# A recurrent layer on eight cores: the opening in two halves of the window, with 64 turns of the identity on TensorE ahead of it

## The chip, the cores and the metric

The kernel runs on one Trainium2 chip, on all eight cores at once. Each core has its own copy of the program and its own data; no core waits for another. The metric is the device time in microseconds (us) of the slowest core, from launch to end. One execution was taken with the hardware profiler; all rows below come from it, and unless a group says otherwise they are of core 7, the slowest one.

## The reference, cut to what matters

```python
xn = _layernorm(x)                                   # x: 1024 rows of 512
proj = xn @ in_proj_w.T                              # gate 8192 | hBC 10240 | dt 128 columns
hBC = silu(causal_conv1d(hBC, conv_w, K=4) + conv_b) # along the 1024 rows
dt = clip(softplus(dt + dt_bias), 0, 100)            # the step sizes, one for each row and head
A_dt = -exp(A_log) * dt                              # summed within and over chunks of 128 rows
Y = Y_diag + Y_off + hs * D                          # recurrence over chunks, from exp of those sums
out = group_rmsnorm(Y * silu(gate)) * norm_w @ out_proj_w.T
x = x + out * silu(ffn(xn))
```

The change concerns the first two lines, the `dt` part of `proj`, and the step sizes.

## The kernel before, in words

**Tiling.** Each core writes 128 of the 1024 rows. It sees a window of 1024 rows that ends with its own, so every core runs the same program. The window is eight row tiles `z` of 128 rows by 512 columns (256 KB each), held in `x_rows[z]` (parts of `u0`, `u1`, `th` and `x_dt`, two tiles to each name). TensorE turns each tile into a PSUM bank (`x_bank(z)`, four 128x128 turns against the identity `ident`). ScalarE copies the bank to `xn_hi` (fp32r) and VectorE writes the rest, bank minus `xn_hi`, to `xn_lo`. Every weight tile (128x512) is split in the same way: ScalarE makes `w_hi` (L515), GpSimd makes `w_lo` (L414). A product is three passes, lo by hi, hi by lo and hi by hi, of four matmuls each, and over the whole window it has two halves of 512 columns: 24 matmuls.

**Weights.** They come in a fixed order (`STREAM`), two tiles (512 KB) to a DMA, all on SyncE's queue. Three pairs of raw buffers hold them, so the DMA of pair q waits until the lows of pair q-3 are made. Before the change the order begins with `in` 0, `dt`, four tiles of the feed-forward gate (`ffg`), `in` 1, four tiles `ffu`, `c` 0 and `in` 2.

**Slots.** The main loop has 72 slots `s`. In slot s TensorE makes the projection of channel tile s, then turns tile s-2, then does one job for each of two more PSUM banks. ScalarE does the first tap of the convolution and the tanh, VectorE the three later taps (`later_taps`, L925) and the silu. Every engine's order is written out by hand, with semaphores between them.

**The opening.** SyncE issues the even x tiles and then weight pair 0, ScalarE the odd x tiles. VectorE takes the statistics of tiles 0 to 3 (L732), sums them up (L735, L737), does the same for tiles 4 to 7, and only then normalises tiles 3 to 7 (L745); ScalarE normalises tiles 0 to 2 in two steps each (L526, L530; `BY_ACT` = 3). GpSimd makes the reciprocal root (`pow`, L409), once for each half. TensorE turns all eight tiles (L1046). Then come the products: `in` 0 (24 matmuls), `dt` (24), `ffg` (12, a job of bank 0), and the eight turns of the step terms (L1097), which need ScalarE's copy of the `dt` product (L645).

**The step sizes.** VectorE adds the bias (L765), ScalarE takes the absolute value and the exponential (L545, L547), VectorE adds 1 (L769), ScalarE takes the logarithm (with a table load ahead of it, L551) and the inverse (L553), and VectorE ends the chain with five operations (L771 to L781) and `adt` (L784). On TensorE `steps_behind` waits in slot 2 for `adt` (L1106, L1108) and then for sums that GpSimd makes from it (L488, L1111, L1112). After that ScalarE's exponentials free the bank `flip`, TensorE turns tile 0 into it (L1204), and VectorE reads it (`cb_lo`, L813).

Of the kernel before, what the change touches and what calls it, by code (L numbers as in the profile page):

```python
# [23 lines left out]
F32 = mybir.dt.float32  # L24
# [36 lines left out]
BY_ACT = 3  # L61
# [61 lines left out]
def slot_weights(s):  # L123

    w = [("in", s)]
    if s == 0:
        w.append(("dt",))
    for b in range(2):
        kind, g, h = job(b, s) or ("", 0, 0)
        if kind == "c":  # L130
            w.append(("c", g))
        if kind in ("gate", "out"):
            w += [(kind, 2 * g + h, k) for k in range(4)]
        if kind in ("ffg", "ffu"):
            w += [(kind, g, k) for k in range(KT)]
    return w
# [42 lines left out]
def build_program():  # L179
# [15 lines left out]
    with ExitStack() as ctx:  # L195
# [143 lines left out]
        def x_bank(z):  # L339

            return (halves(proj[0], 0), halves(proj[0], 1), halves(proj[1], 0), halves(proj[1], 1), halves(flip, 0),
                    halves(flip, 1), bank[0][:, :], bank[1][:, :])[z]
# [22 lines left out]
        def _(sp):  # L365
            for z in range(0, ST, 2):
                sp.dma_start(x_rows[z], x[z * P:(z + 1) * P, :]).then_inc(x_in[z], 16)
# [11 lines left out]

            load_weights(0)  # L380
            sp.dma_start(rows[:, :, :].rearrange("p a h -> p (a h)"),
# [15 lines left out]
        def _(pool):  # L397
# [8 lines left out]
            for n2 in range(2):  # L406
# [15 lines left out]
            split_lows(slot_weights(0))  # L422
# [48 lines left out]
            for s in range(TILES):  # L471
# [11 lines left out]
                if s == SUMS - 1:  # L483
                    pool.wait_ge(pro_dve, 8)
# [24 lines left out]
        def _(act):  # L509
# [23 lines left out]
            for z in range(ST):  # L533
                act.wait_ge(x_t, z + 1)
                act.activation(xn_hi[:, :, z * P:(z + 1) * P], x_bank(z).rearrange("p (k e) -> p k e", k=KT),
                               ACT.Copy).then_inc(xh, 1)
            act.wait_ge(par_in, 80)
            act.activation(rows[:, 1, :], rows[:, 1, :], ACT.Exp).then_inc(pro_act, 1)
            for j in first_slot[1:]:
                split_high(j)  # L540

            def step_sizes():
# [5 lines left out]
                for w in slot_weights(2):  # L548
                    split_high(POS[w])
                act.wait_ge(pro_dve, 2)  # L550
                act.activation(dt, u_z, ACT.Ln).then_inc(pro_act, 1)  # L551
                act.wait_ge(pro_act, 4)
# [85 lines left out]
            for s in range(TILES):  # L638
                if s == 0:

                    act.wait_ge(params, 4)
                    first_tap(0)
                    split_high(POS[("in", 1)])
                    act.wait_ge(dt_mm, 1)
                    act.activation(e_z, proj[1][:, :], ACT.Copy).then_inc(dt_out, 1)  # L645
                    read_job(0, 1)
                    for w in slot_weights(1)[1:]:
                        split_high(POS[w])
                    step_sizes()
# [76 lines left out]
        def _(dve):  # L726

            for n2 in range(2):
                zs = slice(n2 * ST // 2, (n2 + 1) * ST // 2)
                for z in range(zs.start, zs.stop):  # L730
                    dve.wait_ge(x_in[z], 16)
                    dve.bn_stats(st6[:, z, :], x_rows[z]).then_inc(bn, 1)  # L732
                for z in range(zs.start, zs.stop):
# [3 lines left out]
                dve.tensor_scalar(var[:, zs], mv[:, zs, 1:2].rearrange("p t a -> p (t a)"), EPS, None, ALU.add).then_inc(var_eps, 1)  # L737
                if n2 == 0:
                    dve.tensor_scalar(neg_mean[:, :], mv[:, 0:BY_ACT, 0:1].rearrange("p t a -> p (t a)"), -1.0, None,
                                      ALU.mult).then_inc(mean_set, 1)  # L740
            dve.wait_ge(powed, 1)
            for z in range(BY_ACT, ST):
                if z == ST // 2:
                    dve.wait_ge(powed, 2)
                dve.tensor_scalar(x_rows[z], x_rows[z], mv[:, z, 0:1], rstd[:, z:z + 1],  # L745
                                  ALU.subtract, ALU.mult).then_inc(normed, 1)
            for z in range(ST):
                dve.wait_ge(xh, z + 1)
                cols = slice(z * P, (z + 1) * P)
                dve.tensor_tensor(xn_lo[:, :, cols], x_bank(z).rearrange("p (k e) -> p k e", k=KT),  # L750
                                  xn_hi[:, :, cols].bitcast(F32), ALU.subtract).then_inc(xl, 1)
# [10 lines left out]
            def step_sizes():  # L762
# [4 lines left out]
                read_job(0, 1)  # L767
                dve.wait_ge(pro_act, 3)
                dve.tensor_scalar(u_z, e_z, 1.0, None, ALU.add).then_inc(pro_dve, 1)  # L769
                dve.wait_ge(pro_dve, 2)  # L770
                dve.scalar_tensor_tensor(out=e_z, in0=u_z, scalar=-1.0, in1=e_z, op0=ALU.add,  # L771
                                         op1=ALU.subtract).then_inc(pro_dve, 1)
                dve.wait_ge(pro_act, 4)
                dve.scalar_tensor_tensor(out=z_dt, in0=z_dt, scalar=0.0, in1=dt, op0=ALU.max, op1=ALU.add).then_inc(pro_dve, 1)
                dve.wait_ge(pro_act, 5)
                dve.wait_ge(pro_dve, 3)
                dve.tensor_tensor(e_z, e_z, inv, ALU.mult).then_inc(pro_dve, 1)
                dve.wait_ge(pro_dve, 5)
                dve.tensor_tensor(z_dt, z_dt, e_z, ALU.subtract).then_inc(pro_dve, 1)
                dve.wait_ge(pro_dve, 6)  # L780
                dve.tensor_scalar(dt, z_dt, 0.0, DT_MAX, ALU.max, ALU.min).then_inc(pro_dve, 1)  # L781
                dve.wait_ge(pro_dve, 7)
# [168 lines left out]
            for s in range(TILES):  # L951
                if s == 0:
                    later_taps(1)
# [83 lines left out]
        def _(pe):  # L1037
            mm = nc.tensor.matmul
            pe.wait_ge(consts, 1)
            for z in range(ST):  # L1040
                if z < BY_ACT:
                    pe.wait_ge(scaled, z + 1)
                else:
                    pe.wait_ge(normed, z + 1 - BY_ACT)
                for k in range(KT):
                    last = pe.transpose(x_bank(z)[:, k * P:(k + 1) * P], x_rows[z][:, k * P:(k + 1) * P], ident[:, :])  # L1046
                last.then_inc(x_t, 1)
# [254 lines left out]
```

## Time and profile before

| | us |
|---|---|
| median of three runs | 757.33 |
| lowest and highest of them | 755.31, 759.8 |
| time of the profiled execution | 755.44 |
| span of its slowest core (7), first to last instruction | 753.4 |
| span of its fastest core (6) | 749.0 |

About 2 us of the time lie outside the span of the slowest core. A row of the time-ordered view gives the start, the duration of the merged piece, the engine, the line of the kernel, the operation, what it writes and reads, how many instructions are merged, and in brackets the idle time of that engine before it and who ended it. PE is TensorE, DVE is VectorE, ACT is ScalarE, POOL is GpSimd, SPq is the queue of SyncE.

### The profile page before, as it was taken

The numbers are of one execution on the slowest core, as the hardware profiler recorded it, in microseconds if no ns is written. First come the engines' busy times: TensorE is split into PE (matmuls) and PEld (weight loads), VectorE is DVE, ScalarE is ACT, GpSimd is POOL, SyncE is SP. The second block draws the span as 40 slices with busy tenths as digits, with TensorE's granted clock in tenths as the row PEclk, the third lists the DMA queues.
The fourth block names the chain that finished last, engine by engine and source line by source line (L and its number), as shares of the span: only waits on it lengthen the run. The fifth ranks groups of instructions, "written<-read, shape, count | busy, mean of one in ns | idle before, by whom it ended". The sixth has DMA issues, their size and how long they took to land.

```text
span 753.4 us, 12981 instructions; the slowest of 8 cores (749.0 to 753.4 us)
## 1 busy us (share of the span) xinstructions
PE 723.9 (96%) x3680; PEld 603.6 (80%) x3680; DVE 631.4 (84%) x713; ACT 456.6 (61%) x704; POOL 562.3 (75%) x385
## 2 busy tenths in 40 slices
PE   2989899999999999999999999999999999999987
PEld 2867788788888888888888888888888888888762
DVE  4688988898898888888898888888898898888863
ACT  4575757476746676476646676467656675567620
POOL 2565687468983899668984899668984899668940
PEclk9999999999999999999999999999999999999998
DMA  7225432312330233222330244122330244122233
GB/s 217 86 84 192 125 107 82 114 57 86 102 151 29 84 113 142 83 60 83 111 140 29 85 120 149 69 75 80 98 140 29 84 137 153 47 85 85 87 109 140
DMA packets 21093, 76.31 MB, mean 101 GB/s; under 512 B 2720, under 2 KB 3104, under 8 KB 20000
## 3 DMA queue, kind: packets, MB, share of 16 engines
q1 hardware_dynamic: 19152, 65.98, 26.8%
q10 hardware_dynamic: 1872, 9.50, 3.3%
q8 instruction: 32, 0.52, 0.3%
q14 instruction: 37, 0.30, 0.1%
HBM read 75.15 MB, written 0.33 MB: 100 GB/s over the span
## 4 chain that ended last, share of the span: by engine, by line
PE 83%; DVE 5%; issue 3%; DMA 3%; POOL 2%; ACT 2%; ACTq 0%; DVEq 0%; POOLq 0%; SPq 0%
PE proj L1082 47%; PE bank L1062 10%; PE bank L1150 10%; PE flip L1202 7%; PE bank L1158 3%; DMA raw<-weights 2%; PE flip L1204 2%; POOL w_lo L414 2%; DMA x_dt<-x 2%; DVE u L925 1%; PE bank L1082 1%; PE proj L1175 1%; PE bank L1163 1%; ACT w_hi L515 1%; DVE fac L792 1%
## 5 line engine op out<-in xcount | busy, mean ns | idle before, releaser
L414 POOL TENSOR_TENSOR w_lo<-raw,w_hi 128x512 fp32r<-128x512 f32 x219 | 321.9, 1499 | 52.1 <-ACT w_hi L515 52.1
L925 DVE SCALAR_TENSOR_TENSOR u<-proj,cv,u 128x1021 f32<-128x1021 f32 (+2 forms) x216 | 276.0, 1278 | 18.8 <-ACT u L560 3.8
L450 POOL TENSOR_TENSOR xw_lo<-xw,xw_hi 128x896 fp32r<-128x896 f32 x63 | 134.0, 2128 | 85.5 <-ACT xw_hi L622 85.5
L1082 PE MATMUL proj<-xn_hi,w_lo 128*128 128x512 f32 x584 | 159.8, 395 | 3.4 <-DVE u L925 1.7
L1082 PE MATMUL proj<-xn_hi,w_hi 128*128 128x512 f32 x584 | 156.6, 390 | 0.0
L1082 PE MATMUL proj<-xn_lo,w_hi 128*128 128x512 f32 x584 | 156.6, 390 | 0.0
L515 ACT ACTIVATE w_hi<-raw 128x512 fp32r<-128x512 f32 x225 | 127.7, 623 | 41.9 <-DMA raw<-weights 39.5
L629 ACT ACTIVATE th<-u 128x1024 f32<-128x1024 f32 x72 | 76.2, 1058 | 112.0 <-DVE u L925 112.0
L934 DVE SCALAR_TENSOR_TENSOR u<-th,u 128x1024 f32<-128x1024 f32 x72 | 129.0, 1792 | 5.6 <-ACT th L629 5.4
L1082 PEld LDWEIGHTS proj<-xn_lo,w_hi 128*128 128x128 f32 x584 | 109.6, 188 | 23.4
L1082 PEld LDWEIGHTS proj<-xn_hi,w_hi 128*128 128x128 f32 x584 | 109.6, 188 | 23.1
L1082 PEld LDWEIGHTS proj<-xn_hi,w_lo 128*128 128x128 f32 x584 | 106.9, 188 | 25.2 <-issue 4.8
L825 DVE TENSOR_TENSOR xw<-flip,fac 128x896 f32<-128x896 f32 x64 | 69.5, 1087 | 35.0 <-PE flip L1202 34.6
L560 ACT ACTIVATE u<-proj,cv 128x1024 f32<-128x1024 f32 x72 | 86.5, 1201 | 6.5 <-PE flip L1202 4.4
L622 ACT ACTIVATE xw_hi<-xw 128x896 fp32r<-128x896 f32 x64 | 60.9, 952 | 31.6 <-PE bank L1150 19.5
L1202 PEld LDWEIGHTS flip<-ident,u 128*128 128x128 f32 x512 | 59.6, 140 | 10.5 <-issue 2.4
L1202 PE MATMUL flip<-ident,u 128*128 128x128 f32 x512 | 66.4, 272 | 1.5 <-DVE skip L832 1.5
L460 POOL TENSOR_TENSOR mix<-seg,cb 128x512 f32<-128x512 f32 x32 | 43.7, 1367 | 0.0
L608 ACT ACTIVATE seg<-cum_rows,cum_col 128x128 f32<-128x128 f32 x128 | 40.7, 389 | 0.0
L1062 PE MATMUL bank<-w_hi,xn_lo 128*128 128x512 f32 (+1 forms) x88 | 35.7, 406 | 0.3 <-POOL w_lo L414 0.3
L1062 PE MATMUL bank<-w_hi,xn_hi 128*128 128x512 f32 (+1 forms) x88 | 33.9, 386 | 0.0
L1062 PE MATMUL bank<-w_lo,xn_hi 128*128 128x512 f32 (+1 forms) x88 | 33.9, 385 | 0.0
(174 smaller groups left out, 834.6 us busy)
## 6 DMA issues: line engine op xcount, KB each, us to landing
raw<-weights SPq DMA_DIRECT2D x122, 512.0 KB, 3.6
cum_rows<-cum_heads ACTq DMA_DIRECT2D x8, 1024.0 KB, 7.2
u<-x SPq DMA_DIRECT2D x2, 256.0 KB, 5.3
u<-x ACTq DMA_DIRECT2D x2, 256.0 KB, 5.7
th<-x SPq DMA_DIRECT2D x1, 256.0 KB, 8.0
th<-x ACTq DMA_DIRECT2D x1, 256.0 KB, 8.6
x_dt<-x SPq DMA_DIRECT2D x1, 256.0 KB, 9.2
x_dt<-x ACTq DMA_DIRECT2D x1, 256.0 KB, 11.3
```

The lines of the kernel that those rows point to most:

```text
L414: pool.tensor_tensor(w_lo[:, j % RING, :], raw[:, j % (2 * RAW_PAIRS), :], w_hi[:, j % RING, :].bitcast(F32), ALU.subtract).then_inc(lo_po ...
L450: pool.tensor_tensor(xw_lo[:, :, c:c + P], xw[:, t % 2, :].rearrange("p (z c) -> p z c", c=P), xw_hi[:, :, c:c + P].bitcast(F32), ALU.subt ...
L515: act.activation(w_hi[:, j % RING, :], raw_tile(j), ACT.Copy).then_inc(hi_set, 1)
L560: act.activation(u[n % 2][:, :], proj[n % 2][:, :], ACT.Identity, bias=cv[:, 5 * n + 4:5 * n + 5], scale=cv[:, 5 * n + 3:5 * n + 4]).then_ ...
L629: act.activation(th[:, :], u[n % 2][:, :], ACT.Tanh).then_inc(tanhed, 1)
L825: dve.tensor_tensor(two_heads(xw[:, t % 2, :]), two_heads(flip[:, 0:OWN]), fac[:, 0:PRE, 2 * t:2 * t + 2].unsqueeze(3).to_broadcast([P, PR ...
L925: dve.scalar_tensor_tensor(out=u[n % 2][:, back:S], in0=proj[n % 2][:, 0:S - back], scalar=cv[:, 5 * n + j:5 * n + j + 1], in1=u[n % 2][:, ...
L934: dve.scalar_tensor_tensor(out=u[n % 2][:, :], in0=th[:, :], scalar=1.0, in1=u[n % 2][:, :], op0=ALU.add, op1=ALU.mult).then_inc(silued, 1)
L1062: last = mm(dst, a, b[:, 0:dst.shape[-1]], start=(i == 0 and j == 0), stop=(i == len(ws) - 1 and j == 2))
L1082: last = mm(d, a[:, k, :], v[:, k, cols], start=(j == 0 and k == 0), stop=(j == 2 and k == KT - 1))
L1150: last = mm(dst[:, :], a[:, g % 2, z, :], v[:, z, :], start=(j == 0 and z == 0), stop=(j == 2 and z == PRE - 1))
L1202: last = pe.transpose(chunk(flip, z), chunk(u[n % 2], z), ident[:, :])
```

## The change

It does eight things.

1. `BY_ACT` falls from 3 to 1: VectorE normalises tiles 1 to 7.
2. The first weight pair is `dt`, `in` 0 in that order, and SyncE issues it behind x tiles 0 and 2 and ahead of 4 and 6.
3. VectorE takes the statistics of tiles 0 to 3, then of tile 4, normalises 1 to 3, takes the statistics of 5 and 6, makes `xn_lo` of 0 and 1, takes the statistics of 7, sums up the second half, makes `xn_lo` of 2 and 3, normalises 4 to 7 and makes their `xn_lo`.
4. TensorE turns the identity 64 times into `bank[1]` before anything else.
5. TensorE then turns tiles 0 to 3, makes the first halves of `dt` and `in` 0, turns tiles 4 to 7, makes the second halves of `dt` and `in` 0, turns the step terms, and does the `ffg` job. The banks of tiles 0, 1 and of tiles 2, 3 change places.
6. ScalarE's splits of the opening are set between its copies `xn_hi`.
7. The addition of 1 in the step sizes goes from VectorE to ScalarE. Of the splits for slot 1, two come ahead of the first tap, two behind the exponentials, and the last two behind the logarithms.
8. VectorE starts the step sizes before the later taps of tile 0, and the taps come behind the addition of the bias.

The diff, cut to its core:

```diff
@@ -58,7 +58,8 @@
-BY_ACT = 3
+BY_ACT = 1
+WARM = 64
@@ -122,9 +123,7 @@
 def slot_weights(s):
...
-    w = [("in", s)]
-    if s == 0:
-        w.append(("dt",))
+    w = [("in", s)] if s else [("dt",), ("in", 0)]
@@ -338,7 +337,7 @@
         def x_bank(z):
...
-            return (halves(proj[0], 0), halves(proj[0], 1), halves(proj[1], 0), halves(proj[1], 1), halves(flip, 0),
+            return (halves(proj[1], 0), halves(proj[1], 1), halves(proj[0], 0), halves(proj[0], 1), halves(flip, 0),
...
         def raw_tile(j):
@@ -363,8 +362,9 @@
         @block.sync
         def _(sp):
-            for z in range(0, ST, 2):
-                sp.dma_start(x_rows[z], x[z * P:(z + 1) * P, :]).then_inc(x_in[z], 16)
+            def load_x(zs):
+                for z in zs:
+                    sp.dma_start(x_rows[z], x[z * P:(z + 1) * P, :]).then_inc(x_in[z], 16)
...
             def load_weights(q):
@@ -377,7 +377,9 @@
+            load_x(range(0, ST // 2, 2))
...
+            load_x(range(ST // 2, ST, 2))
@@ -403,7 +405,7 @@
-            for n2 in range(2):
+            def powers(n2):
@@ -419,7 +421,10 @@
-            split_lows(slot_weights(0))
+            powers(0)
+            split_lows(slot_weights(0)[:2])
+            powers(1)
+            split_lows(slot_weights(0)[2:])
@@ -481,7 +486,7 @@
-                    pool.wait_ge(pro_dve, 8)
+                    pool.wait_ge(pro_dve, 7)
@@ -530,26 +535,35 @@
-            for z in range(ST):
-                act.wait_ge(x_t, z + 1)
-                act.activation(xn_hi[:, :, z * P:(z + 1) * P], x_bank(z).rearrange("p (k e) -> p k e", k=KT),
-                               ACT.Copy).then_inc(xh, 1)
+            def x_high(zs):
+                for z in zs:
+                    act.wait_ge(x_t, z + 1)
+                    act.activation(xn_hi[:, :, z * P:(z + 1) * P], x_bank(z).rearrange("p (k e) -> p k e", k=KT),
+                                   ACT.Copy).then_inc(xh, 1)
+            x_high(range(ST // 2))
+            for j in first_slot[1:4]:
+                split_high(j)
+            x_high(range(ST // 2, ST))
+            for j in first_slot[4:]:
+                split_high(j)
...
-            for j in first_slot[1:]:
-                split_high(j)
-            def step_sizes():
+            def exponentials():
...
-                for w in slot_weights(2):
-                    split_high(POS[w])
-                act.wait_ge(pro_dve, 2)
+                act.wait_ge(pro_act, 3)
+                act.activation(u_z, e_z, ACT.Identity, bias=1.0).then_inc(pro_act, 1)
+            def logarithms():
+                act.wait_ge(pro_act, 4)
...
-                act.wait_ge(pro_act, 4)
+                act.wait_ge(pro_act, 5)
...
             def first_tap(n):
@@ -638,15 +652,22 @@
+                    act.wait_ge(dt_mm, 1)
+                    act.activation(e_z, proj[1][:, :], ACT.Copy).then_inc(dt_out, 1)
+                    second_slot = [POS[w] for w in slot_weights(1)]
+                    for j in second_slot[:2]:
+                        split_high(j)
...
-                    split_high(POS[("in", 1)])
-                    act.wait_ge(dt_mm, 1)
-                    act.activation(e_z, proj[1][:, :], ACT.Copy).then_inc(dt_out, 1)
+                    exponentials()
+                    for j in second_slot[2:4]:
+                        split_high(j)
...
-                    for w in slot_weights(1)[1:]:
+                    logarithms()
+                    for j in second_slot[4:]:
+                        split_high(j)
+                    for w in slot_weights(2):
...
-                    step_sizes()
@@ -725,30 +746,48 @@
         @block.vector
         def _(dve):
...
-            for n2 in range(2):
-                zs = slice(n2 * ST // 2, (n2 + 1) * ST // 2)
-                for z in range(zs.start, zs.stop):
+            half = ST // 2
+            def statistics(zs):
+                for z in zs:
...
-                for z in range(zs.start, zs.stop):
+            def variances(zs):
+                for z in zs:
...
-                dve.tensor_scalar(var[:, zs], mv[:, zs, 1:2].rearrange("p t a -> p (t a)"), EPS, None, ALU.add).then_inc(var_eps, 1)
-                if n2 == 0:
-                    dve.tensor_scalar(neg_mean[:, :], mv[:, 0:BY_ACT, 0:1].rearrange("p t a -> p (t a)"), -1.0, None,
-                                      ALU.mult).then_inc(mean_set, 1)
+                dve.tensor_scalar(var[:, zs.start:zs.stop], mv[:, zs.start:zs.stop, 1:2].rearrange("p t a -> p (t a)"), EPS,
+                                  None, ALU.add).then_inc(var_eps, 1)
+            def normalise(zs):
+                for z in zs:
+                    dve.tensor_scalar(x_rows[z], x_rows[z], mv[:, z, 0:1], rstd[:, z:z + 1],
+                                      ALU.subtract, ALU.mult).then_inc(normed, 1)
+            def x_low(zs):
+                for z in zs:
+                    dve.wait_ge(xh, z + 1)
+                    cols = slice(z * P, (z + 1) * P)
+                    dve.tensor_tensor(xn_lo[:, :, cols], x_bank(z).rearrange("p (k e) -> p k e", k=KT),
+                                      xn_hi[:, :, cols].bitcast(F32), ALU.subtract).then_inc(xl, 1)
+            statistics(range(half))
+            variances(range(half))
+            dve.tensor_scalar(neg_mean[:, :], mv[:, 0:BY_ACT, 0:1].rearrange("p t a -> p (t a)"), -1.0, None,
+                              ALU.mult).then_inc(mean_set, 1)
+            statistics(range(half, half + 1))
...
-            for z in range(BY_ACT, ST):
-                if z == ST // 2:
-                    dve.wait_ge(powed, 2)
-                dve.tensor_scalar(x_rows[z], x_rows[z], mv[:, z, 0:1], rstd[:, z:z + 1],
-                                  ALU.subtract, ALU.mult).then_inc(normed, 1)
-            for z in range(ST):
-                dve.wait_ge(xh, z + 1)
-                cols = slice(z * P, (z + 1) * P)
-                dve.tensor_tensor(xn_lo[:, :, cols], x_bank(z).rearrange("p (k e) -> p k e", k=KT),
-                                  xn_hi[:, :, cols].bitcast(F32), ALU.subtract).then_inc(xl, 1)
+            normalise(range(BY_ACT, half))
+            statistics(range(half + 1, ST - 1))
+            x_low(range(2))
+            statistics(range(ST - 1, ST))
+            variances(range(half, ST))
+            x_low(range(2, half))
+            dve.wait_ge(powed, 2)
+            normalise(range(half, ST))
+            x_low(range(half, ST))
@@ -764,22 +803,21 @@
-                read_job(0, 1)
-                dve.wait_ge(pro_act, 3)
-                dve.tensor_scalar(u_z, e_z, 1.0, None, ALU.add).then_inc(pro_dve, 1)
-                dve.wait_ge(pro_dve, 2)
+                later_taps(1)
+                dve.wait_ge(pro_act, 4)
...
-                dve.wait_ge(pro_act, 4)
+                read_job(0, 1)
+                dve.wait_ge(pro_act, 5)
...
-                dve.wait_ge(pro_act, 5)
-                dve.wait_ge(pro_dve, 3)
+                dve.wait_ge(pro_act, 6)
+                dve.wait_ge(pro_dve, 2)
...
+                dve.wait_ge(pro_dve, 4)
+                dve.tensor_tensor(z_dt, z_dt, e_z, ALU.subtract).then_inc(pro_dve, 1)
...
-                dve.tensor_tensor(z_dt, z_dt, e_z, ALU.subtract).then_inc(pro_dve, 1)
+                dve.tensor_scalar(dt, z_dt, 0.0, DT_MAX, ALU.max, ALU.min).then_inc(pro_dve, 1)
...
-                dve.tensor_scalar(dt, z_dt, 0.0, DT_MAX, ALU.max, ALU.min).then_inc(pro_dve, 1)
-                dve.wait_ge(pro_dve, 7)
@@ -950,7 +988,6 @@
-                    later_taps(1)
@@ -1037,14 +1074,19 @@
         def _(pe):
...
-            for z in range(ST):
-                if z < BY_ACT:
-                    pe.wait_ge(scaled, z + 1)
-                else:
-                    pe.wait_ge(normed, z + 1 - BY_ACT)
-                for k in range(KT):
-                    last = pe.transpose(x_bank(z)[:, k * P:(k + 1) * P], x_rows[z][:, k * P:(k + 1) * P], ident[:, :])
-                last.then_inc(x_t, 1)
+            for _ in range(WARM):
+                pe.transpose(bank[1][:, 0:P], ident[:, :], ident[:, :])
+            def turn_x(zs):
+                for z in zs:
+                    if z < BY_ACT:
+                        pe.wait_ge(scaled, z + 1)
+                    else:
+                        pe.wait_ge(normed, z + 1 - BY_ACT)
+                    for k in range(KT):
+                        last = pe.transpose(x_bank(z)[:, k * P:(k + 1) * P], x_rows[z][:, k * P:(k + 1) * P], ident[:, :])
+                    last.then_inc(x_t, 1)
...
             def weight_ready(w):
@@ -1068,16 +1110,7 @@
-                    passes = [(lo, xn_hi), (hi, xn_lo), (hi, xn_hi)]
-                    if w == ("in", 0):
-                        passes = [(lo, xn_hi), (hi, xn_hi), (hi, xn_lo)]
-                    for j, (a, v) in enumerate(passes):
-                        if w == ("in", 0) and j != 1:
-                            pe.wait_ge(xl if j else xh, ST // 2 * (n2 + 1))
-                        if w == ("in", 0) and j == 0:
-                            pe.wait_ge(xl, n2 + 1)
+                    for j, (a, v) in enumerate([(lo, xn_hi), (hi, xn_lo), (hi, xn_hi)]):
@@ -1088,20 +1121,39 @@
             def own_lo(k):
...
-            def step_terms():
-                window_product(("dt",), [slice(0, 512), slice(512, S)], [halves(proj[1], n2) for n2 in range(2)]).then_inc(dt_mm, 1)
-                do_job(0, 0)
+            def half_product(w, n2, d):
+                hi, lo = (t.rearrange("p (k e) -> p k e", k=KT) for t in weight_ready(w))
+                pe.wait_ge(xh, ST // 2 * (n2 + 1))
+                for j, (a, v) in enumerate(((lo, xn_hi), (hi, xn_hi), (hi, xn_lo))):
+                    if j == 2:
+                        pe.wait_ge(xl, ST // 2 * (n2 + 1))
+                    for k in range(KT):
+                        last = mm(d, a[:, k, :], v[:, k, n2 * 512:(n2 + 1) * 512], start=(j == 0 and k == 0),
+                                  stop=(j == 2 and k == KT - 1))
+                return last
+            def opening():
+                half = ST // 2
+                turn_x(range(half))
+                pe.wait_ge(xl, 1)
+                half_product(("dt",), 0, halves(proj[1], 0))
+                half_product(("in", 0), 0, halves(proj[0], 0))
+                turn_x(range(half, ST))
+                half_product(("dt",), 1, halves(proj[1], 1)).then_inc(dt_mm, 1)
+                half_product(("in", 0), 1, halves(proj[0], 1)).then_inc(proj_mm, 1)
...
+                do_job(0, 0)
...
             def steps_behind():
...
-                pe.wait_ge(pro_dve, 8)
+                pe.wait_ge(pro_dve, 7)
@@ -1205,12 +1257,14 @@
-                passed(pe, taps, 3 * (s - 1))
-                last = window_product(("in", s), [slice(0, 512), slice(512, S)], [halves(proj[s % 2], n2) for n2 in range(2)])
-                last.then_inc(proj_mm, 1)
...
-                    step_terms()
+                    opening()
+                else:
+                    passed(pe, taps, 3 * (s - 1))
+                    last = window_product(("in", s), [slice(0, 512), slice(512, S)],
+                                          [halves(proj[s % 2], n2) for n2 in range(2)])
+                    last.then_inc(proj_mm, 1)
...
```

## Rows read from the trace of the kernel before

**Rows 1.** Page: time span and busy shares of the whole execution.

```profile
span 753.4 us, 12981 instructions; the slowest of 8 cores (749.0 to 753.4 us)
...
PE 723.9 (96%) x3680; PEld 603.6 (80%) x3680; DVE 631.4 (84%) x713; ACT 456.6 (61%) x704; POOL 562.3 (75%) x385
```

**Rows 2.** Cores: span and mean granted clock.

```profile
core 3: 750.1 us, clock 1.000
...
core 6: 749.0 us, clock 1.000
...
core 7: 753.4 us, clock 0.997
```

**Rows 3.** In order of time, core 7, all engines, the opening.

```profile
8.91 0.37 DVE L735 BATCH_NORM_AGGREGATE mv<-st 128x2 f32<-128x6 f32 x4
...
10.11 1.28 DVE L732 BATCH_NORM_STATS2 st<-th 128x6 f32<-128x512 f32 x2 [0.48 <-DMA th<-x]
...
11.57 1.93 ACT L530 ACTIVATE u<-u,rstd 128x512 f32<-128x512 f32 x3
...
13.89 0.69 DVE L732 BATCH_NORM_STATS2 st<-x_dt 128x6 f32<-128x512 f32 x1 [1.47 <-DMA x_dt<-x]
...
14.75 0.63 ACT L515 ACTIVATE w_hi<-raw 128x512 fp32r<-128x512 f32 x1 [1.24 <-DMA raw<-weights]
...
16.60 1.86 DVE L745 TENSOR_SCALAR th<-th,mv,rstd 128x512 f32<-128x512 f32 x2 [0.98 <-POOL rstd L409]
...
18.39 0.99 DVE L745 TENSOR_SCALAR x_dt<-x_dt,mv,rstd 128x512 f32<-128x512 f32 x2
...
19.30 2.47 DVE L750 TENSOR_TENSOR xn_lo<-proj,xn_hi 128x512 fp32r<-128x512 f32 x4
...
21.04 1.29 ACT L535 ACTIVATE xn_hi<-bank 128x512 fp32r<-128x512 f32 x2 [0.26 <-PE bank L1046]
...
21.39 1.17 PE L1082 MATMUL proj<-xn_hi,w_lo 128*128 128x512 f32 x4
```

**Rows 4.** In order of time, TensorE of core 0, the turns of x.

```profile
13.26 3.65 PE L1046 MATMUL proj<-ident,u 128*128 128x128 f32 x16 [13.26 <-ACT u L530]
...
18.53 1.04 PE L1046 MATMUL bank<-ident,x_dt 128*128 128x128 f32 x8
```

**Rows 5.** In order of time, TensorE of core 7 (PEld: its weight loads), slots 1 to 4.

```profile
35.90 1.17 PE L1082 MATMUL proj<-xn_hi,w_lo 128*128 128x512 f32 x4
...
45.73 0.76 PEld L1082 LDWEIGHTS proj<-xn_hi,w_lo 128*128 128x128 f32 x4 [0.25 <-issue]
...
51.44 1.74 PE L1106 MATMUL flip<-xw,later 128*128 128x512 f32 x4
...
55.28 0.46 PE L1111 MATMUL flip<-mix,ones 128*128 128x128 f32 x2 [1.87 <-POOL mix L488]
...
57.86 2.02 PE L1204 MATMUL flip<-c_t,u 128*128 128x128 f32 x16 [0.82 <-ACT e_cum L573]
...
75.89 1.06 PE L1202 MATMUL flip<-ident,u 128*128 128x128 f32 x8 [1.48 <-DVE skip L832]
```

**Rows 6.** In order of time, core 7, the low of one weight tile and the step sizes.

```profile
30.72 1.29 POOL L414 TENSOR_TENSOR w_lo<-raw,w_hi 128x512 fp32r<-128x512 f32 x1
...
36.26 1.23 DVE L765 TENSOR_TENSOR mix<-flip,rows 128x1024 f32<-128x1024 f32 x1 [3.68 <-PE flip L1097]
...
38.47 1.05 ACT L545 ACTIVATE ff_h<-mix 128x1024 f32<-128x1024 f32 x1
...
42.36 1.28 ACT L551 ACT_TABLE_LOAD   x1
...
61.23 1.09 DVE L813 TENSOR_TENSOR cb_lo<-flip,cb_hi 128x896 fp32r<-128x896 f32 x1 [2.12 <-ACT cb_hi L666]
```

**Rows 7.** Stretches of the end, TensorE of core 7: us, busy, granted clock, DMA.

```profile
730.00:734.00 4.00, 2.01 (x8) 1.00 0.43 131
734.00:738.00 4.00, 4.00 (x9) 0.59 0.21 25
```

## The prediction

> **What bounds the kernel now.** I read the head of the page first: TensorE is busy for 723.9 of 753.4 us [rows 1], so a gain can only come out of the 29.5 us in which it is idle, or out of turns that run at the low clock. The reader is to see next where those 29.5 us lie. TensorE of core 7 makes its first product at 21.39 us [rows 3], has pauses of 1.87, 0.82 and 1.48 us further on [rows 5] and a few under 1 us behind them, and is as good as never idle from 140 to 700 us. The end depends on VectorE and DMAs that the change leaves alone. So the change acts on the first 60 us, and what it wins or loses there goes through to the end, if no pause up to 140 us takes it up.
>
> The granted clock of the opening stands at full, yet the pace of the turns shows both levels: on core 0 sixteen turns take 3.65 us from 13.26 on, 0.215 us each, and eight at 18.53 take 1.04 us, 0.11 each [rows 4]. The first is the pace of 1.2 GHz, the second of 2.4 GHz. TensorE had done nothing at all before the sixteen, and some 5 us of turns before the eight.
>
> **Measure of the sum.** I follow core 7, as the slowest core is the time: 753.4 us of span [rows 1], 755.44 of device time. The median is 757.33, 1.9 above it; I add the difference that I find to the median. Two marks of before serve for comparison. Slot 1 starts on TensorE at 35.90 and `steps_behind` comes to its second part (L1111) at 55.28 [rows 5]. From 21.39 to 35.90 stand 60 wide products and 8 turns; 8 turns at 0.11 leave 0.2275 us for a product.
>
> **First half of x.** VectorE has the sums of tiles 0 to 3 done at about 9.6, as before [rows 3]. Its next instruction is now the statistics of tile 4, and the normalising of 1 to 3 is queued behind that. Tile 4 was there at 10.11 [rows 3]. It now lands behind the 512 KB of weight pair 0 on the same queue. Its new time is in no row. The early bound is the old 10.1; the late one is 14.7, when the weights, then last, were there [rows 3]. I take the middle, 12.4, which is also about where eight or nine of ten 256 KB units are in, if all ten are in at 14.7. The Trainium skill, "DMA: Bandwidth & Descriptors", section on queues, rings and completion order, says that an engine takes the descriptors of one ring in order; by that the early bound would fall away and the sum move to the late side.
>
> From 12.4: statistics 0.7, three normalisings at 0.5 (0.99 for two [rows 3]) to 14.6, statistics of 5 and 6 (1.3 [rows 3]) to 15.9, two lows at 0.62 (2.47 for four [rows 3]), the first done at 16.5 and the second at 17.15, statistics of 7 to 17.85, sums 0.6 (0.37 and what follows it [rows 3]) to 18.45, lows of 2 and 3 to 19.7. ScalarE keeps up: tile 0 is scaled at 11.4 (0.65 for one of three from 11.57 on and one centring less [rows 3]), a copy `xn_hi` takes 0.6 (1.29 for two [rows 3]).
>
> **TensorE.** The 64 turns start at 1.8. All at 0.11 they would end at 8.8; with 5 us at the low clock they end near 11. Both lie before tile 0 is ready, so they cost nothing; if all ran at 0.215 they would end at 15.6. The two passes of `dt` that need only `xn_hi` start at 16.6 and end at 18.4; the third waits until 19.7, **a new pause of 1.3**, and ends at 20.6. `in` 0, first half: 12 x 0.2275 to 23.35. The second half is normalised by then: four at 0.5 end at 21.7, at the 0.93 of the row beside GpSimd's work [rows 3] at 23.4. GpSimd's `pow`, for which VectorE idled 0.98 before [rows 3], lies beside VectorE's lows. Sixteen turns to 25.1. Four copies on ScalarE from 23.9 on end at 26.3, **a pause of 1.2**. Then 24 products to 31.75, 8 turns to 32.65, `ffg` (12) to 35.4. Slot 1 starts at 35.4 in place of 35.90, **0.5 earlier**. The 4.8 us by which products start earlier are spent on the 1.75 of turns that now lie between them and the 2.5 of pauses.
>
> **Step sizes.** The terms are turned at 32.65 in place of 36.2 [rows 6]: the `ffg` job went behind them. VectorE's addition (1.23 [rows 6]) ends at 33.95; the later taps of tile 0 come after it, beside ScalarE's work. ScalarE: three operations of 1.05 [rows 6] with 0.1 between to 37.4, two splits to 38.6, the tanh of `ffg` (0.6, as a copy of the same width) to 39.2, the table load of 1.28 [rows 6], logarithm and inverse to 42.7. Before, the sums of GpSimd were there 19.0 us after that addition began (36.26 to 55.28 [rows 5, 6]); so now at 51.7. The added operation on ScalarE replaces one of the same kind on VectorE and is counted in the three.
>
> **What stands behind them.** Queued behind ScalarE's inverse are the splits of the last `ffu` tile and of `c` 0, done at 43.3 and 43.9; GpSimd's lows of 1.3 (0.63 a split [rows 3], 1.29 a low [rows 6]) follow at 44.6 and 45.9. TensorE does `in` 1 from 35.4 to 40.85, three `ffu` tiles to 42.9, and **waits 1.7** for the fourth and 0.6 for `c`. From 35.90 to 51.44 stood 60 wide products, a pause of 0.25 [rows 5] and `c`; `c` is therefore 1.6. It ends at 47.55, `in` 2 at 53.0. From 51.44 to 55.28 there are 1.97 of work besides the 1.87 of pause [rows 5]; the sums of 51.7 are ready, the pause of **1.87 is gone**, and L1111 starts at 54.97 in place of 55.28. Sum at this mark: -0.3 us: -0.5, plus 2.3 of new waits less the 0.25, less 1.87. After it the way is the old one: VectorE idles 2.12 before `cb_lo` [rows 6], so work taken off it earlier (1.47 of addition) only lengthens that idle time, and the pauses at 75.89 and later stay. Forecast: 757.33 - 0.3 = **757.0 us**.
>
> The other cores were earlier before (core 6 by 4.4 us [rows 2]) because their last x tile came earlier; in the new order the last tiles have slack and tile 4 has none, so they would come closer to core 7 and lose some 2 us each. This does not show in the time.
>
> **Rivals.** *Tile 4 comes early.* If weights and x on one queue share the engines so well that tile 4 is there at 10.1, all up to L1111 moves by 2.3: 754.7. If besides that the last two splits are no longer late for TensorE, 2.3 more: 752.4. For it speaks that all eight x tiles were in at 13.9 and the weights only 0.9 later [rows 3]; against it the order on the queue.
>
> *Tile 4 comes with the last bytes*, at 14.7: 2.3 the other way, 759.3.
>
> *The clock falls in the pauses* (the case on the slow side). TensorE does four turns at 11.5 and is idle to about 13.7, does twelve with gaps, and pauses to 16.6. Near the end of the run it was idle for 2 of the 4 us from 730 to 734, and from 734 to 738 the granted clock was 0.59, mostly the 1.2 GHz level [rows 7]. If the first-half products run so, the first eight end at 20.2 and cost 0.5, the next four 0.9, the twelve of `in` 0 2.75: 4.2 in all, 761.2; if only the first twelve do, 1.4, 758.4. It decides once the pause before the products is as long as that one at the end. Against it: the same pause at the end left other cores at full clock (core 3 has mean 1.000 [rows 2]).
>
> *The turns do not raise the clock*, so the change does not do what it says. The 64 turns end at 15.6, the sixteen of the first four tiles at 19.05, and products start 2.5 later, at the low clock: 3.9 to 6.7, 761 to 764. Core 0 speaks against it: between its turns at 0.215 and those at 0.11 there was nothing but turns [rows 4]. The Trainium skill, "TensorE: Matmul & The Clock Gate", Part 4 on the PE-mode transpose, says that a transpose does not count as a busy TensorE; by that rule this rival would be the outcome, and the trace disagrees.
>
> **How the numbers follow.** Forecast 0.42; tile 4 early 0.26, of which 0.17 reach the second step; tile 4 late 0.10; clock falls 0.17, of which 0.13 near its upper price or together with a late tile; turns without effect 0.05. A measurement of this kernel tells about 0.5%, 3.8 us, from no change. So faster by more 0.17, slower by more 0.18, within 0.65. The range of 8 in 10 goes from 752.0 to 762.0: below lies the tail of the first rival, above that of the last two. The forecast's own range, with tile 4 within 1.2 us of 12.4 and the normalising at 0.5 or 0.93, is 755.5 to 758.5.
>
> **What would show it.** Right: VectorE idle from 9.6 to about 12.4 ahead of the statistics of tile 4; first product near 16.6, a pause inside the first `dt` half, slot 1 at 35 to 36; pauses in `ffu` and before `c` released by GpSimd's low; no pause before L1111. Wrong: statistics of tile 4 right behind the sums; products spaced by 0.43 in place of 0.23; turns of the identity still at 0.215 when they end; or a pause before L1204 or later that differs from the 0.8 to 1.5 of before, which would mean that the way beyond 55 us is not the old one.

## The result and the profile after

The changed kernel takes 760.71 us (median of 20 runs) against 756.40 for the kernel before: ratio 1.0066, 95% interval 1.0045 to 1.0087, some 5 us slower. The forecast was 757.0, 0.3 below the 757.33 of that time: no change. The range of 752 to 762 holds the time, but the forecast has the move wrong. In the profiled execution one core (3) also lost its clock in the middle of the run and spans 768.0 us, so I read cores 4 and 7. Spans and clocks:

```profile
core 4: 756.2 us, clock 0.995
...
core 7: 758.3 us, clock 0.993
```

Against [rows 2] core 7 is 4.9 us longer; the median core of a die goes from about 750.5 to 757. TensorE's rows of core 7 come next, in order of time, with VectorE's statistics and normalising of the opening:

```profile
1.90 8.65 PE L1078 MATMUL bank<-ident 128*128 128x128 f32 x64 [1.90 <-POOL ident L403]
...
14.21 0.69 DVE L754 BATCH_NORM_STATS2 st<-th 128x6 f32<-128x512 f32 x1 [4.37 <-DMA th<-x]
14.82 1.44 DVE L766 TENSOR_SCALAR u<-u,mv,rstd 128x512 f32<-128x512 f32 x3
...
15.49 2.79 PE L1088 MATMUL proj<-ident,u 128*128 128x128 f32 x12 [2.90 <-DVE u L766]
...
19.12 1.16 PE L1132 MATMUL proj<-xn_hi,w_lo 128*128 128x512 f32 x4 [0.84 <-ACT xn_hi L541]
...
27.83 1.17 PE L1132 MATMUL proj<-xn_hi,w_lo 128*128 128x512 f32 x4 [1.00 <-ACT xn_hi L541]
```

The 64 turns take 8.65 us; all at 0.215 they would take 13.8. So turns alone raise the clock, as [rows 4] said. The Trainium skill ("TensorE: Matmul & The Clock Gate", Part 4: PE-mode transpose) has it that a transpose does not count as a busy TensorE; this trace disagrees. Tile 4 comes at 14.21, near the late bound, and VectorE idles 4.37 us with three normalisings queued behind. TensorE then idles 2.90 us, and its next twelve turns take 2.79, the pace of 1.2 GHz again. The granted clock shows it too (TensorE of core 7: us, busy, granted clock, DMA):

```profile
16.00:17.00 1.00, 1.00 (x6) 0.50 1.02 315
```

By its first product, at 19.12, the clock is full again. This is core 7 alone; on the other seven the clock stays at 1.00, and on core 4 tile 4 comes at 12.12 and the first product at 17.36. Now core 4 from slot 1 on, where the larger loss lies:

```profile
35.96 1.07 PE L1115 MATMUL proj<-xn_hi,w_lo 128*128 128x512 f32 x4
...
42.76 0.39 PE L1104 MATMUL bank<-w_hi,xn_lo 128*128 128x512 f32 x1
...
46.18 0.47 PE L1104 MATMUL bank<-w_hi,xn_lo 128*128 128x512 f32 x1 [2.58 <-POOL w_lo L416]
...
48.38 1.09 PE L1115 MATMUL bank<-xn_hi,w_lo 128*128 128x132 f32 x4 [1.01 <-POOL w_lo L416]
...
50.98 2.01 PE L1115 MATMUL proj<-xn_hi,w_lo 128*128 128x512 f32 x4
...
57.71 1.66 PE L1158 MATMUL flip<-xw,later 128*128 128x512 f32 x4
...
61.94 2.02 PE L1256 MATMUL flip<-c_t,u 128*128 128x128 f32 x16 [0.82 <-ACT e_cum L587]
```

TensorE waits 2.58 us in the `ffu` job and 1.01 before `c`, both for GpSimd's lows, and behind that four products take 2.01 us in place of 1.17. The stretches of the same core show the clock (us, busy, granted clock, DMA):

```profile
44.00:46.00 2.00, 0.00 (x0) 1.00 0.60 244
46.00:48.00 2.00, 1.20 (x3) 0.67 0.00 0
48.00:50.00 2.00, 1.61 (x8) 0.50 0.28 49
50.00:52.00 2.00, 2.00 (x9) 0.50 0.57 221
52.00:54.00 2.00, 2.00 (x7) 0.62 0.00 0
54.00:56.00 2.00, 2.00 (x10) 1.00 0.01 4
```

Behind the two pauses the clock goes to its lower level, 1.2 GHz. The trace has this on all eight cores, for 7 to 10 us. ScalarE and GpSimd of core 7, on which those two waits hang:

```profile
40.18 3.08 POOL L416 TENSOR_TENSOR w_lo<-raw,w_hi 128x512 fp32r<-128x512 f32 x2 [5.04 <-ACT w_hi L520]
45.23 5.75 POOL L416 TENSOR_TENSOR w_lo<-raw,w_hi 128x512 fp32r<-128x512 f32 x3 [1.96 <-ACT w_hi L520]
```

```profile
41.06 1.28 ACT L565 ACT_TABLE_LOAD   x1
42.35 1.06 ACT L565 ACTIVATE mix<-xw 128x1024 f32<-128x1024 f32 x1
43.51 1.06 ACT L567 ACTIVATE skip<-mix 128x1024 f32<-128x1024 f32 x1
44.48 1.65 ACT L520 ACTIVATE w_hi<-raw 128x512 fp32r<-128x512 f32 x3
```

As foreseen, the last two splits stand behind the table load, the logarithm and the inverse, and GpSimd idles 1.96 us for them. The pause of 1.87 before the sums [rows 5] is gone.

**The account of cores 4 and 7.** TensorE of the same core in the kernel before, in order of time, at two marks, the start of slot 1 and the products of `c_t`:

```profile
33.47 1.17 PE L1082 MATMUL proj<-xn_hi,w_lo 128*128 128x512 f32 x4
...
55.41 2.02 PE L1204 MATMUL flip<-c_t,u 128*128 128x128 f32 x16 [0.82 <-ACT e_cum L573]
```

They are 21.94 us apart; now they stand at 35.96 and 61.94, 25.98 apart. So 2.5 us are lost before slot 1 and 4.0 between the two marks. The span of core 4 grows from 750.9 to 756.2, by 5.3, so 1.2 of these 6.5 are regained behind the second mark. Core 4 is on the mild side. The same two marks of core 7 stood at 35.90 and 57.86 [rows 5]; now:

```profile
36.98 1.07 PE L1115 MATMUL proj<-xn_hi,w_lo 128*128 128x512 f32 x4
...
63.70 2.02 PE L1256 MATMUL flip<-c_t,u 128*128 128x128 f32 x16 [0.82 <-ACT e_cum L587]
```

The slowest core of before thus loses 1.1 us before slot 1 and 4.8 between the marks, and regains 0.9 behind them: the 4.9 of its span, about the loss of the time. Over the eight cores the distance of the marks was 21.94 to 21.96 and is now 25.76 to 27.13 (median 26.71), and slot 1 starts 2.3 us later in the median (35.7 against 33.4). Two theories: A, the loss behind slot 1 comes from the late splits, by the pause and by the clock that it costs; B, the loss is VectorE's wait for tile 4 in the opening.

### The profile page after: what moved, and what is told of

Read it like the earlier page. It is cut to its first block, busy times and chain, and to the rows that moved or that the text cites. A ratio compares the mean times of both kernels' runs of the same rounds, so it can differ in the third digit from the quotient of the medians.

```text
span 768.0 us, 13110 instructions; the slowest of 8 cores (756.1 to 768.0 us)
## 1 busy us (share of the span) xinstructions
PE 738.1 (96%) x3744; PEld 615.9 (80%) x3744; DVE 642.8 (84%) x714; ACT 453.8 (59%) x701; POOL 560.2 (73%) x385
## 4 chain that ended last, share of the span: by engine, by line
PE 79%; DVE 7%; issue 4%; POOL 3%; DMA 3%; ACT 3%; SPq 0%; DVEq 0%; ACTq 0%; POOLq 0%
PE proj L1115 44%; PE bank L1104 9%; PE bank L1202 9%; PE flip L1254 6%; PE bank L1210 3%; DVE u L972 2%; PE flip L1256 2%; PE bank L1115 2%; POOL w_lo L416 2%; DMA raw<-weights 2%; DMA th<-x 1%; DVE u L963 1%; PE proj L1132 1%; PE proj L1227 1%; ACT w_hi L520 1%
## 5 line engine op out<-in xcount | busy, mean ns | idle before, releaser
L1115 PE MATMUL proj<-xn_hi,w_lo 128*128 128x512 f32 x568 | 157.1, 399 | 3.4 <-DVE u L963 1.8
L1115 PE MATMUL proj<-xn_lo,w_hi 128*128 128x512 f32 x568 | 153.0, 391 | 0.0
L1115 PE MATMUL proj<-xn_hi,w_hi 128*128 128x512 f32 x568 | 152.3, 390 | 0.0
L972 DVE SCALAR_TENSOR_TENSOR u<-th,u 128x1024 f32<-128x1024 f32 x72 | 139.4, 1936 | 6.7 <-ACT th L643 6.5
L1115 PEld LDWEIGHTS proj<-xn_lo,w_hi 128*128 128x128 f32 x568 | 107.4, 189 | 23.0
L1115 PEld LDWEIGHTS proj<-xn_hi,w_lo 128*128 128x128 f32 x568 | 105.1, 190 | 24.9 <-issue 4.7
L1115 PEld LDWEIGHTS proj<-xn_hi,w_hi 128*128 128x128 f32 x568 | 106.6, 188 | 22.5
L863 DVE TENSOR_TENSOR xw<-flip,fac 128x896 f32<-128x896 f32 x64 | 69.6, 1087 | 35.8 <-PE flip L1254 33.4
L1104 PE MATMUL bank<-w_hi,xn_hi 128*128 128x512 f32 (+1 forms) x88 | 34.2, 388 | 0.0
```

Of the source, the lines that this page charges most:

```text
L863: dve.tensor_tensor(two_heads(xw[:, t % 2, :]), two_heads(flip[:, 0:OWN]), fac[:, 0:PRE, 2 * t:2 * t + 2].unsqueeze(3).to_broadcast([P, PR ...
L972: dve.scalar_tensor_tensor(out=u[n % 2][:, :], in0=th[:, :], scalar=1.0, in1=u[n % 2][:, :], op0=ALU.add, op1=ALU.mult).then_inc(silued, 1)
L1104: last = mm(dst, a, b[:, 0:dst.shape[-1]], start=(i == 0 and j == 0), stop=(i == len(ws) - 1 and j == 2))
L1115: last = mm(d, a[:, k, :], v[:, k, cols], start=(j == 0 and k == 0), stop=(j == 2 and k == KT - 1))
```

## The experiments

All were timed over five rounds against the kernel before, on the same chip (1 to 4 on one, 5 to 8 on another). Times are medians; "changed kernel" is 760.71. The interval of a ratio is about 1 us wide to each side, that of the changed kernel 1.6. A difference of less than some 2 us is therefore not told by the times alone, and marks of all eight cores, from one execution each, stand beside it.

**1. Six splits ahead of the logarithm.**

```diff
-                    for j in second_slot[2:4]:
+                    for j in second_slot[2:]:
                         split_high(j)
                     read_job(0, 1)
                     logarithms()
-                    for j in second_slot[4:]:
-                        split_high(j)
```

> The changed kernel with all six splits of slot 1 ahead of ScalarE's logarithm and inverse (the last two stood behind them). Theory A (the pause of 2.6 us in the ffu job, ended by GpSimd's low, is what costs, by itself and because the granted clock falls to 0.5 behind it): the pause shrinks to under 0.3 us, the one before c stays near 1, the clock stays at 1.00 from 44 to 56 us, adt comes some 1.2 us later and L1163 gets a pause of about 1.5 back; L1256 starts 3 to 4 us earlier than in the changed kernel and the time is 2.5 to 4 us below it, 757 to 758. Theory B (the loss is made in the first 36 us, by VectorE's wait for x tile 4): less than 1 us changes.

756.73 us, ratio 1.0014 (0.9996 to 1.0033): 4.0 us below the changed kernel, level with before. TensorE of core 2 in order of time, and its stretches:

```profile
42.50 0.47 PE L1102 MATMUL bank<-w_hi,xn_lo 128*128 128x512 f32 x1 [0.51 <-DVE y_diag L888]
...
47.49 1.16 PE L1113 MATMUL proj<-xn_hi,w_lo 128*128 128x512 f32 x4 [0.68 <-POOL w_lo L416]
...
55.87 0.46 PE L1161 MATMUL flip<-mix,ones 128*128 128x128 f32 x2 [0.94 <-POOL mix L493]
```

```profile
44.00:46.00 2.00, 2.00 (x14) 1.00 0.54 209
46.00:48.00 2.00, 1.32 (x10) 1.00 0.90 176
48.00:50.00 2.00, 2.00 (x10) 1.00 0.24 94
```

The waits for the lows of the fourth `ffu` tile and of `c` are gone, though the second was expected to stay. What is left are pauses of 0.51 (for VectorE), 0.68 and, before the sums, 0.94, where 1.5 was expected, and the clock stays up. The time is a little below the 757 to 758 that were expected. On core 4 the marks are 35.76 and 57.83, 22.07 apart; on all eight cores they are 22.05 to 22.11 apart, nearly as before the change. Theory A holds for all but 0.1 us of what is lost between the marks.

**2. The pauses filled with turns.** Nothing is ready earlier; TensorE turns the identity instead of idling.

```diff
+                    if w == ("ffu", 0, KT - 1):
+                        turn_identity(26)
                     hi, lo = weight_ready(w)
...
                 if kind == "c":
+                    if g == 0:
+                        turn_identity(10)
```

> The changed kernel with 26 turns of the identity into the free bank 1 ahead of the fourth ffu tile and 10 ahead of c, 36 x 0.11 = 4.0 us of turns, about as long as the two pauses that they fill. Nothing gets ready earlier. Theory A, its part on the clock: the clock stays at 1.00, in 2 takes 5.45 us in place of 6.7 and c 1.6 in place of 2.6, and L1256 comes about 2.5 us earlier. If only the pauses cost and not the clock: no gain, or a loss of up to 0.5 us where the turns outlast the pauses.

758.34 us, ratio 1.0037 (1.0023 to 1.0051): 2.4 below the changed kernel. TensorE of core 4:

```profile
34.99 1.07 PE L1121 MATMUL proj<-xn_hi,w_lo 128*128 128x512 f32 x4
...
42.47 3.00 PE L1080 MATMUL bank<-ident 128*128 128x128 f32 x26
...
49.14 1.17 PE L1121 MATMUL proj<-xn_hi,w_lo 128*128 128x512 f32 x4 [0.15 <-POOL w_lo L416]
...
58.94 2.02 PE L1264 MATMUL flip<-c_t,u 128*128 128x128 f32 x16 [0.82 <-ACT e_cum L587]
```

The marks are 34.99 and 58.94 here, 23.95 apart against 25.98. That is 2.0 us for the clock alone; the other 2.0 of the 4.0 are the late lows themselves. On all eight cores the distance is 23.89 to 24.02. So of the 4.8 us of the median core the clock costs 2.8 and the lows 2.0.

**3. Without the 64 turns.** `WARM = 0`.

> The changed kernel without the 64 turns of the identity at its start. If they do what they are for: the sixteen turns of the first half run at 0.215 us each and at least the first eight products at 0.43, slot 1 starts 1.5 to 3.5 us later, and the time rises by about as much, to 762 to 764. If they are idle work: no difference beyond 0.5 us.

762.44 us, ratio 1.0083 (1.0069 to 1.0096): 1.7 above the changed kernel, but the intervals overlap. In the traces the first four products run at half pace on six of eight cores, and slot 1 starts at 36.6 in the median and 38.4 at the latest, against 35.7 and 37.0. Core 5:

```profile
14.38 2.79 PE L1088 MATMUL proj<-ident,u 128*128 128x128 f32 x12 [1.25 <-DVE u L766]
...
18.01 2.05 PE L1132 MATMUL proj<-xn_hi,w_lo 128*128 128x512 f32 x4 [0.84 <-ACT xn_hi L541]
```

**4. Statistics of tile 4 behind the normalising of 1 to 3.**

```diff
-            statistics(range(half, half + 1))
             dve.wait_ge(powed, 1)
             normalise(range(BY_ACT, half))
-            statistics(range(half + 1, ST - 1))
+            statistics(range(half, ST - 1))
```

> The changed kernel with the statistics of x tile 4 behind the normalising of tiles 1 to 3 (they stood ahead of it). Theory B (VectorE's wait of 2.5 to 4.4 us for tile 4 holds up the first half): the three normalisings start at about 11.4 in place of 13.5 us, the first product 1.3 to 2.2 us earlier, and slot 1 and the end as much earlier, 758.5 to 759.5. Theory A alone: slot 1 comes earlier, but what stands behind it is the same, so the end moves with it all the same; less than 0.5 us at the end would mean that something between takes it up.

759.59 us, ratio 1.0048 (1.0036 to 1.0060): 1.1 below the changed kernel, and again the intervals overlap. Slot 1 starts at 34.0 in the median against 35.7, and at 35.8 at the latest against 37.0. Core 3:

```profile
10.99 1.46 DVE L766 TENSOR_SCALAR u<-u,mv,rstd 128x512 f32<-128x512 f32 x3 [1.23 <-POOL rstd L411]
...
13.50 1.29 DVE L754 BATCH_NORM_STATS2 st<-th 128x6 f32<-128x512 f32 x2 [1.04 <-DMA th<-x]
...
16.33 1.17 PE L1131 MATMUL proj<-xn_hi,w_lo 128*128 128x512 f32 x4 [2.49 <-DVE xn_lo L773]
...
19.09 2.04 PE L1131 MATMUL proj<-xn_lo,w_hi 128*128 128x512 f32 x4
```

The normalising starts at 10.99, yet the lows still stand behind three statistics. TensorE is now idle for longer in one piece, 2.49 us, and on this core the clock falls behind it. The marks stay 25.68 to 26.78 apart, so this edit does nothing for the loss behind slot 1. Theory B is right for the smaller part: by the medians about a quarter, with an interval that reaches down to nothing.

**5. Both edits.**

> The changed kernel with both edits: six splits ahead of the logarithm, and the statistics of tile 4 behind the normalising of 1 to 3. If the two losses are separate and add up, 4.0 and 1.1 us come off: 755.5 to 756, level with the kernel before or 1 us below it. If they are one loss seen from two sides: no better than the splits alone, 756.7.

755.23 us, ratio 0.9991 (0.9978 to 1.0004): 5.5 below the changed kernel, against 4.0 + 1.1 for the edits one by one. Within the intervals the losses are separate and add up. The traces have both: slot 1 at 34.2 in the median, and marks 22.05 to 22.07 apart.

**6. Both edits and 20 more turns** after the turns of the first four tiles.

```diff
                 turn_x(range(half))
+                turn_identity(20)
                 pe.wait_ge(xl, 1)
```

> The kernel of both edits with 20 more turns of the identity (2.2 us) between the turns of the first four tiles and the first product, where TensorE idles 1.3 to 2.5 us. On core 3 of the run with only the statistics moved, the first sixteen products ran at half pace behind an idle time of 2.49 us, on its other cores they did not. If that costs the slowest core: 0.5 to 1 us below the kernel of both edits. If the idle time is mostly too short to matter: the same time, or up to 0.9 us more where the turns outlast the idle time.

754.98 us, ratio 0.9986 (0.9977 to 0.9995). This is below the kernel before by about 1 us and the best of all; from experiment 5 it differs by less than the intervals tell. In the traces, the kernel of both edits has one core (7) with a clock under 1 between 15 and 21 us, this one has none.

**7. The kernel before with the 64 turns, nothing else.**

> The kernel before with the 64 turns of the identity at its start and nothing else. The turns of x then run at 0.11 us from the first one on. They are held up by ScalarE's and VectorE's normalising, so only the last eight count: 0.9 us earlier on a core like core 7 before, 0 to 0.3 on the others. Expected 755.6 to 756.6, no loss. A loss would mean that the turns disturb the loads.

755.95 us, ratio 1.0002 (0.9993 to 1.0012): no change. Core 1, the slowest of the profiled execution (758.27 us, the longest of eleven), and its stretch from 12 to 20 us:

```profile
1.90 9.24 PE L1041 MATMUL bank<-ident 128*128 128x128 f32 x64 [1.90 <-POOL ident L401]
12.53 1.85 PE L1048 MATMUL proj<-ident,u 128*128 128x128 f32 x12 [1.39 <-ACT u L530]
17.22 1.09 PE L1048 MATMUL proj<-ident,u 128*128 128x128 f32 x4 [2.83 <-DVE u L745]
```

```profile
12.00:20.00 8.00, 3.35 (x18) 0.77 0.59 207
```

The first twelve turns of x take 1.85 us, where twelve at the low pace take 2.79, but TensorE then waits 2.83 us for VectorE, and the clock is lost again. It falls between 12 and 24 us on five of the eight cores, and again behind the pause of 1.87 before the sums on three (1, 2 and 6); on no core of the kernel before does it fall in the first 60 us. That this takes back what the faster turns give is likely; no run shows it apart.

**8. Both edits, weights behind all of x.**

```diff
-            load_x(range(0, ST // 2, 2))
+            load_x(range(0, ST, 2))
             load_weights(0)
-            load_x(range(ST // 2, ST, 2))
```

> The kernel of both edits with weight pair 0 issued behind all x tiles, as before the change. Tile 4 then comes near 10 us in place of 13 and VectorE idles no more between the normalising and its statistics; but ScalarE's split of dt waits for the weights until 13.5 to 14.7 and holds up the copies xn_hi behind it, by 1.5 to 3 us. If the order of the loads was right for the changed order of work: 0.5 to 2 us slower than both edits alone. If tile 4's late landing is the larger evil: up to 1 us faster.

756.71 us, ratio 1.0015 (1.0003 to 1.0027): 1.5 above experiment 5, and slot 1 starts at 35.2 in the median against 34.2. Core 7:

```profile
14.41 0.63 ACT L519 ACTIVATE w_hi<-raw 128x512 fp32r<-128x512 f32 x1 [2.12 <-DMA raw<-weights]
...
17.13 1.17 PE L1128 MATMUL proj<-xn_hi,w_lo 128*128 128x512 f32 x4 [2.76 <-ACT xn_hi L540]
```

Now ScalarE stands at the weights, with the copies `xn_hi` queued behind. The order of loads in the change is right; what was wrong is that VectorE looked at tile 4 too early.

## Why the prediction was wrong, step by step

**Clock and turns.** Right that the turns raise the clock and end, on core 7 at 10.55, before TensorE has tile 0 (11.97). "So they cost nothing" left out what they give: 1.7 us by the medians, 0.9 at slot 1 in the traces (experiment 3).

**First half of x.** Tile 4 was taken at 12.4, between 10.1 and 14.7. It came at 12.12 on core 4 and 14.21 on core 7. The bounds held, and on no core was it there before 12.05, so the early bound did fall away; core 7, on which I made the sum, was near the late one.

**TensorE up to slot 1.** The pause of 1.3 in the first half of `dt` came as 0.65 to 0.71, and not at all on core 7; the 1.2 before the second halves came as 1.00. Slot 1 was foreseen at 35.4; it starts at 35.96 on core 4 and 36.98 on core 7, so on core 7 the term of -0.5 is +1.1, with tile 4 there 1.8 later than the sum had it.

**The other cores.** I had them lose some 2 us each at slot 1; core 4 lost 2.5, the median core 2.3. "This does not show in the time" holds for this part: with the splits mended, the time is that of before.

**What stands behind the step sizes: here the prediction failed.** I foresaw the wait for the fourth `ffu` tile and for `c`, for the right reason, at 1.7 and 0.6. They came as 2.58 and 1.01 to 1.27. One part of the difference is the lows: three in 5.75 us, 1.9 each, where I took 1.29 [rows 6]. That was a low alone; six merged ones of the same trace took 8.99 us from 36.63 on, 1.5 each. That they lengthen beside VectorE's work on the same stretch was seen and not tested apart. The larger term is one that the sum lacked and so put at nothing: behind these pauses the clock falls. That is 2.8 us between the marks of the median core, and 2.4 of the time by the medians (experiment 2). From slot 1 to the products of `c_t` the sum had 0.2 us more than before (2.3 of new waits less 0.25 and 1.87); it was 4.8 on core 7. I had this mechanism as a rival, with [rows 7] as its evidence, but asked only about the pause before the first product, and not about the two behind slot 1 that my own sum had just made. The rival's price of 4.2 us is near the measured loss by chance: most of the loss has another place.

**After the mark.** Right in the main: on core 7 the pause of 0.82 stays, the one of 1.48 [rows 5] is now 1.24, and the next four are 0.7 to 1.1. The idle time of VectorE ahead of `cb_lo` only grows, from 2.12 us to 6.95. The 0.9 us regained behind the mark the sum did not have.

**The rivals.** Tile 4 early did not happen; tile 4 late did, on core 7. VectorE's wait for it costs 1.1 us by the medians of experiment 4. The clock also fell near where the rival of the falling clock had it, in a pause of the first half, but on core 7 alone and only for twelve turns, 2.79 us in place of 1.54; the products that it priced ran at the full pace. Turns without effect: refuted.

## What to carry to other kernels

When a sum moves a wait, ask of every new pause on TensorE not only how long it is but whether the clock survives it. The length of one pause does not settle that: one of 2.03 us left the clock up on core 1 of experiment 2 and cost it on core 7 of experiment 5, and the same 1.87 before the sums left it up on all cores of the kernel before and cost it on three of experiment 7. The pair of 2.6 and 0.6 to 1.3 cost it on all eight cores, a further 2 to 3 us. Filling such a pause with turns of the identity into a free bank buys that part back; moving two 0.6 us instructions ahead of a table load and two functions buys all of it. In an order written by hand, an instruction that waits for a load belongs behind all that does not need the load.

## What the runs showed that was not expected

The granted clock of a stretch can be at full while the pace of the turns is half. TensorE of core 0 of the kernel before, where the turns of [rows 4] take 0.215 us each:

```profile
12.00:14.00 2.00, 0.74 (x4) 1.00 0.77 198
14.00:16.00 2.00, 2.00 (x11) 1.00 0.95 271
```

Read the spacing of the instructions as well. And the 64 turns change nothing in the kernel before but, by the medians, 1.7 us in the changed one, where the first products follow the turns more closely.
